# Cross attention: transposing the probabilities ahead of the second tile's projection instead of inside it

## The diff under test

The transposes of the probabilities of lag 2 no longer come after the third pass of `PASSES` in the second tile's projection (nine passes of it behind them), but directly after the x transposes of the second tile, ahead of the whole projection. The instructions themselves and what they wait for are the same.

```diff
-            def project(b, i, t, between=None):
+            def project(b, i, t):
@@
                 last.then_inc(projB_psum, 1)
                 for n, (part, w, k) in enumerate(PASSES):
-                    if n == 3 and between is not None:
-                        between(b, i)
                     at, n0 = (SW + P, D - P) if k == 0 else (OFFSET[k], WIDTH[k])
@@
                 if live(0):
                     transpose_x(b, i, 1)
+                if live(1) and live(2):
+                    transpose_prob(b, i)
                 if live(1):
-                    project(b, i, 1, transpose_prob if live(2) else None)
+                    project(b, i, 1)
                 if live(2):
                     mix(b, i, 0, 2)
```

## The program it belongs to

```python
text_p  = x @ W_text + b_text            # 512 -> 512
audio_p = ctx @ W_audio + b_audio        # 384 -> 512
Q = layer_norm(text_p, g1, beta1)
K = layer_norm(audio_p, g2, beta2)
alpha = softmax((Q @ K.T) / sqrt(512))   # over 77 keys
H = (alpha @ audio_p) @ W_out + b_out
return layer_norm(H + x, g_out, beta_out)
```

## Where the time went without the edit

| | |
|---|---|
| time, median of 3 runs | 300.85 us (298.25 to 301.59) |
| profiled execution: its own time, its span | 298.81 us, 297.1 us |
| busy: PE, PEld, DVE, ACT, POOL | 276.5, 249.0, 239.5, 188.8, 213.2 us |
| chain that ended last: PE, DVE, DMA, ACT | 84%, 8%, 2%, 1% |
| of that, PE by line: L1020, L1032, L979, L1012, L1001 | 42%, 15%, 10%, 7%, 2% |
| from 100 to 250 us: PE busy, granted TensorE clock | 150.00 us, 1.00 |
| idle before the score add of L744 (64 times), the part that waits for the matmuls of L1020 | 15.4 us, 12.1 us |

### Its profile

One profiled execution on the slowest core, in us unless ns is written; L12 is line 12 of the kernel. 1 busy time (PEld: TensorE's weight loads), 2 busy tenths in 40 slices (PEclk: granted clock), 3 DMA queues, 4 the chain that ended last, 5 costly groups with the idle time before them and its releaser, 6 DMA issues.

```text
span 297.1 us, 6236 instructions
## 1 busy us (share of the span) xinstructions
PE 276.5 (93%) x1721; PEld 249.0 (84%) x1721; DVE 239.5 (81%) x670; ACT 188.8 (64%) x473; POOL 213.2 (72%) x226
## 2 busy tenths in 40 slices
PE   7788999799999999999999999999999999999850
PEld 6568759699999999999999999999999999999730
DVE  2699692479888888889888888898888888888764
ACT  3681272224677777777777777777777777777661
POOL 5099300011468888889898988898989898888974
PEclk9997999799999999999999999999999999999985
DMA  6926974001224434443333444333443443442124
GB/s 188 370 82 211 345 241 130 15 1 38 71 76 162 158 144 169 159 160 143 142 141 141 146 163 149 141 141 141 141 141 141 160 157 142 171 166 87 73 106 177
DMA packets 20643, 43.31 MB, mean 146 GB/s; under 512 B 2019, under 2 KB 4655, under 8 KB 20631
## 3 DMA queue, kind: packets, MB, share of 16 engines
q1 hardware_dynamic: 20055, 42.12, 40.0%
q10 hardware_dynamic: 576, 1.05, 1.0%
HBM read 21.19 MB, written 16.78 MB: 128 GB/s over the span
## 4 chain that ended last, share of the span: by engine, by line
PE 84%; DVE 8%; DMA 2%; SPq 1%; issue 1%; ACT 1%; POOL 1%; POOLq 0%; DVEq 0%
PE psY L1020 42%; PE psO L1032 15%; PE psT L979 10%; PE psY L1012 7%; PE psE L1001 2%; DMA vec_rows<-in_L_xattn_b_text_dram 2%; PE psY L940 2%; DVE wo_hi L655 1%; PE psY L970 1%; PE psT L940 1%; DVE waste_dve L634 1%; DVE x_lo L618 1%; DVE hid L766 1%; PE psE L960 1%; PE psD L970 1%
## 5 line engine op out<-in xcount | busy, mean ns | idle before, releaser
L1020 PE MATMUL psY<-proj_hi,x_hi 128*128 128x464 f32 (+3 forms) x256 | 86.3, 337 | 0.0
L1020 PE MATMUL psY<-proj_hi,x_lo 128*128 128x464 f32 (+3 forms) x256 | 83.3, 325 | 0.0
L1020 PE MATMUL psY<-proj_lo,x_hi 128*128 128x464 f32 (+3 forms) x256 | 83.3, 325 | 0.0
L377 POOL TENSOR_TENSOR zs<-zs,shift 128x512 f32<-128x512 f32 x59 | 76.1, 1290 | 4.6
L371 POOL TENSOR_TENSOR zs<-zs,gain 128x512 f32<-128x512 f32 x59 | 76.1, 1291 | 1.0 <-ACT zs L532 1.0
L383 POOL TENSOR_TENSOR rstd<-stat_eps,neg_half 128x4 f32<-128x4 f32 x31 | 31.5, 1017 | 56.7 <-DVE stat_eps L755 56.7
L514 ACT ACTIVATE x_hi<-psT 128x512 fp32r<-128x512 f32 x64 | 38.3, 599 | 43.3 <-PE psT L979 43.2
L521 ACT ACTIVATE waste_act<-hid,sc 128x512 bf16<-128x512 f32 x64 | 45.9, 717 | 7.9 <-DVE hid L766 5.8
L1020 PEld LDWEIGHTS psY<-proj_hi,x_lo 128*128 128x128 f32 x256 | 48.6, 190 | 1.6
L1020 PEld LDWEIGHTS psY<-proj_hi,x_hi 128*128 128x128 f32 x256 | 48.9, 191 | 0.7
L1020 PEld LDWEIGHTS psY<-proj_lo,x_hi 128*128 128x128 f32 x256 | 48.9, 191 | 0.7
(11 more groups left out here) (219 smaller groups left out, 481.8 us busy)
## 6 DMA issues: line engine op xcount, KB each, us to landing
xs<-in_x_dram SPq DMA_DIRECT2D x64, 256.0 KB, 2.8
out_dram<-zs SPq DMA_DIRECT2D x29, 512.0 KB, 3.6
out_dram<-zs SPq DMA_DIRECT2D x6, 256.0 KB, 2.0
xs<-in_L_xattn_W_text_dram SPq DMA_DIRECT2D x4, 256.0 KB, 4.7
xs<-in_L_xattn_W_out_dram SPq DMA_DIRECT2D x1, 1024.0 KB, 8.6
wa<-in_L_xattn_W_audio_dram SPq DMA_DIRECT2D x1, 768.0 KB, 8.2
proj_hi<-proj_hi SPq DMA_DIRECT2D x1, 768.0 KB, 5.5
proj_lo<-proj_lo SPq DMA_DIRECT2D x1, 768.0 KB, 4.6
```

The source lines that it names most:

```text
L377: nc.gpsimd.tensor_tensor(zs[:, q, t, :], zs[:, q, t, :], shift[:], ALU.add).then_inc(out_ready, 1)
L1020: last = nc.tensor.matmul(psY[:, t, to:to + n0], part[:, par, t, k * P:(k + 1) * P], w[:, q, at:at + n0], start=(n == 0), stop=(n == len(P ...
```

## Expected

TensorE was taken to set the pace, busy without a gap through the loop. Waits of +0.155 less 0.09 us saved gave +0.065 us per step over 30 steps, +2 us: 302.8 us, range 299.3 to 306.0.

## On the chip

New time over old: 1.0075, so slower.

The changed kernel takes 303.1 us (median of 22 runs, 299.86 to 306.84), the kernel before 300.61 us (22 runs, 298.12 to 303.38). The ratio, taken over the runs within 1.5% of their kernel's fastest (the profiled execution after, 304.8 us, is not among them), is 1.0075, with a 95% interval from 1.0047 to 1.0104: a loss of 1.4 to 3.1 us.

What follows compares the result with a forecast made beforehand.

Steps and rivals of the forecast that it cites:

- the exponentials come too late for the new place: At the first B pass, probabilities wanted at about 192.88, but ScalarE's second exponential complete at 193.01 in that step.
- a wait isn't made good: The chain behind the probabilities starts at the previous step's last projection pass, so TensorE's delay moves it along.
- 30 equal steps of the loop: TensorE waits 0.40, 0.14, 0.05 and 0.03 us in a turn's four steps, averaged to 0.155 over 30 steps.
- the hand-over from ScalarE to TensorE: From exponentials complete to transposes takes 0.27 us, read in the tail: complete at 283.76, transposed from 284.03.
- the four distances: Slacks between the last exponential and the new place in a turn's four steps: -0.13, 0.13, 0.22 and 0.24 us.
- The saving of one switch: Joining both transpose groups pays once for the longer first matmul (0.42 against 0.33 us): about 0.09 us per step, 2.7 in all.
- The way to the other side: Chain tightens by itself, exponentials some 0.2 us earlier, only the switch left: 298.5 us; faster by over 1% given 0.08.

## Afterwards

### Why the total was right and its terms were not

The predicted 302.8 us and the direction held; the measured median is 303.1 us. That the total came so close is luck: it was added up from 4.65 us of waits less 2.7 us of saving, where the traces show 2.49 us of waits and no saving, two misses in opposite directions.

- **Main cause of the outcome: TensorE waits for the exponentials.** With the transposes of the probabilities reading a constant, so that nothing has to be waited for, the stretch from the second projection of step 1 to the last score add took 219.17 us, the same as before the change, against 221.66 us in the changed kernel. All 2.49 us are these waits. They fit the 1.4 to 3.1 us of the timed runs. That the exponentials come too late for the new place, as the prediction said, was right, and so was that a wait isn't made good: six waits of 0.17 us lengthen the loop by 1.02 us.

- **Where they lie was wrong: the prediction spread them over 30 equal steps of the loop.** It took 0.155 us of wait a step (4.65 us). In the loop only six steps wait, 0.17 us each, 1.02 us in all. With the new place in the loop alone the stretch grows by the same 1.02 us (the time of that kernel, 300.14 us, 0.9968 to 1.0053 of the kernel before, is too coarse to show it). The step that failed is the hand-over from ScalarE to TensorE, from the end of the last exponential to the transposes. It was taken as 0.27 us from the tail of the kernel before, but there TensorE was not waiting. The transposes stand behind eight keep-alive matmuls (L876, matmuls of the identity), which run up to them, and no wait is marked:

```profile
282.24 1.95 PE L876 MATMUL psY<-ident 128*128 128x128 f32 x16
...
283.92 0.26 PEld L1001 LDWEIGHTS psE<-ident,prob 128*77 128x77 f32 x2
```

  In the five other traces taken (two of the changed kernel, three of the kernels tried beside it) that distance in the tail is 0.25 to 2.13 us. Where TensorE did wait in the same trace, in the first step with probabilities, load and matmul start 0.05 us after the end of the exponentials at 66.66, as they do in the loop after the change:

```profile
66.47 0.19 ACT L541 ACTIVATION_READ_ACCUMULATOR prob<-logits,neg_max 128x1 f32 x1
...
66.71 0.21 PEld L1001 LDWEIGHTS psE<-ident,prob 128*77 128x77 f32 x2 [0.36 <-ACT prob L541]
```

  With 0.05 us, the four distances that the prediction read between the last exponential and the new place (-0.13, 0.13, 0.22 and 0.24 us) leave a wait of 0.18 us in one step of the turn and none in the other three, close to what the loop shows.

- **The ends were left out.** With the new place only in the steps outside the loop the kernel took 302.71 us, 1.0068 of the kernel before, and its trace shows 1.51 us of loss (0.85 at the start, 0.60 at the end, 0.06 between). The first step with probabilities has no mix ahead of the transposes: TensorE reaches their weight load 2.9 us after the end of the projection that starts the chain, and the chain up to the exponentials takes 4.0 us. The last step has no x transposes: 3.3 us against 4.1. In a full step it is 4.3 us against 4.1 to 4.45. So 1.47 of the 2.49 us come from 2 of the 31 steps that changed (the prediction counted 30).

- **The saving of one switch (0.09 us a step, 2.7 us) was not there.** The prediction read that the first matmul behind transposes takes longer, and counted on paying for it once where the two groups of transposes are joined. The longer first matmul inside the projection did vanish: from its start to the next of 384 columns it was 0.26 us (194.06 to 194.32), and after the change the two are 0.18 us apart:

```profile
204.18 0.34 PE L1018 MATMUL psY<-proj_hi,x_hi 128*128 128x384 f32 x1
...
204.36 0.34 PE L1018 MATMUL psY<-proj_lo,x_hi 128*128 128x384 f32 x1
```

  But the second group of transposes now starts later: 0.44 us after the first x transpose (202.55 to 202.99), where the projection before started after 0.36 (192.52 to 192.88). These 0.08 us cancel it, and with a constant in place of the probabilities a turn takes 28.24 us against 28.23. A likely reason, argued and not isolated: inside the projection the weight load began 0.20 us ahead of its matmul, behind a wide pass; behind the short x transposes only 0.11 us ahead (202.88 to 202.99). The Trainium skill, TensorE: Matmul & The Clock Gate, Step-by-step: what each phase is for, says that the next weights load while the matmul ahead of them runs. The two distances here agree with that, since a short matmul hides less of a load. The rows before the change:

```profile
192.52 0.60 PE L979 MATMUL psT<-ident,xs 128*128 128x128 f32 x4
...
193.72 0.35 PEld L1001 LDWEIGHTS psE<-ident,prob 128*77 128x77 f32 x2
...
193.92 0.38 PE L1001 MATMUL psE<-ident,prob 128*77 128x128 f32 x2
```

- **The way to the other side did not happen.** It was that the chain from a projection to the exponentials tightens by itself, since VectorE and ScalarE no longer wait for the transposes inside the projection. From the end of a projection to the last exponential it takes 4.45 us in the step that waits after the change and 4.23 and 4.10 us in the next two, the same before and after. VectorE and ScalarE only idle longer: VectorE's score add waits 24.5 us in all for the projection instead of 12.1.

Why one step of four has the longer chain is read from the order of the work and was not tried. The six waits are in the first step of each turn of VectorE's loop, which has six turns; TensorE's loop has seven, and the first step of its first turn does not wait. VectorE after the change, a waiting step and the ordinary one ahead of it (timeline):

```profile
191.42 0.24 DVE L744 TENSOR_TENSOR sc<-psY,sc_part 128x78 f32<-128x78 f32 x1 [0.64 <-PE psY L1018]
...
192.25 0.09 DVE L745 DVE_READ_ACCUMULATOR2_ANT stat<- 128x1 f32 x1
192.46 0.16 DVE L755 SCALAR_TENSOR_TENSOR stat_eps<-stat,psD 128x4 f32<-128x4 f32 x1
192.77 0.75 DVE L766 SCALAR_TENSOR_TENSOR hid<-psO,inv_sum,xs 128x512 f32<-128x512 f32 x1
```

```profile
184.36 0.24 DVE L744 TENSOR_TENSOR sc<-psY,sc_part 128x78 f32<-128x78 f32 x1 [0.65 <-PE psY L1018]
...
185.19 0.08 DVE L745 DVE_READ_ACCUMULATOR2_ANT stat<- 128x1 f32 x1
185.31 0.16 DVE L755 SCALAR_TENSOR_TENSOR stat_eps<-stat,psD 128x4 f32<-128x4 f32 x1
185.41 0.75 DVE L766 SCALAR_TENSOR_TENSOR hid<-psO,inv_sum,xs 128x512 f32<-128x512 f32 x1
```

From the score add to the residual it is 1.35 us in the first and 1.05 in the second, 0.30 of the 0.35 us by which the chains differ. Between reading the sum of the quadratic form (L745) and the next operation (L755) the loop of VectorE turns; the gap there is 0.12 us against 0.04, and the rest comes behind L755, whose successor starts 0.31 us after it instead of 0.10. The Trainium skill, Advanced Engine Details and Errata, Control Flow Timing, gives a compare-and-branch about 108 ns. The 0.08 us by which the first gap is longer are near that. Where the 0.21 us behind L755 come from is open.

### What to carry to other kernels

Before moving an operation earlier on the engine that sets the pace, set the time at which its input is ready against the time at which it will now be asked for, in every kind of step: a step of the loop, the turn of the loop, the first and the last step of the pipeline. Read the hand-over between engines from a place where the receiving engine really waits; the tail, where other work filled the 0.27 us, was not one. The ends have less work to hide a chain, and two of them cost more here (1.47 us) than 28 steps of the loop (1.02 us). Joining two groups of like operations saved no switch here, since the second group started with a gap of its own.

### What was unexpected of the hardware

The hand-over from ScalarE's last exponential to a waiting TensorE took 0.05 us, all after the change: in a step of the loop (195.84 to 195.89), in the first step with probabilities (68.11 to 68.16) and in the last (280.67 to 280.72).

The 8 keep-alive matmuls of the tail, behind the last of the waits and outside the 2.49 us, took 3.30 us in one trace of the changed kernel and 3.21 us with the new place at the ends, but 1.79 us in the other trace of the changed kernel and in all three kernels that don't wait in the last step. The granted clock, in the 4 us around their start after the change and in those around the same work before (PE, PEld, DVE, ACT, POOL busy, PEclk, DMA share, GB/s):

```profile
284.00:288.00 4.00, 2.72 (x13) 2.42 (x13) 3.48 (x10) 1.59 (x6) 3.50 (x5) 0.76 0.01 4
```

```profile
280.00:284.00 4.00, 2.73 (x20) 2.43 (x20) 3.27 (x9) 2.50 (x7) 3.84 (x5) 1.00 0.13 51
```

A mean of 0.76 says that TensorE spent about half of the stretch at the lower of its levels, 1.2 GHz, after idling for 1.3 us just ahead; before, it idled as long and kept 2.4 GHz. Two of three traces with a wait in the last step show the fall and none of three without, so the change may have a hand in it, but one execution of the changed kernel kept the clock, and it stays open. It adds 1.4 to 1.5 us to these matmuls where it happens.
